# Flamingo gated block: the unturned half of the symmetric sum on VectorE, a router in column groups, a shared expert with stationary weights

### What does this kernel compute?

```python
def xattn(h, adj_raw, Wq, Wk, gamma_raw):          # h: context, adj_raw: layernorm(x)
    sim = einsum('bhnd,bhmd->bnm', Q, K) / (sqrt(d) * H)
    threshold = top_k(sim, 153)[0][:, :, -1:]
    A = sigmoid(sim) * (sim >= threshold)
    A = (A + swapaxes(A, -1, -2)) * 0.5            # the symmetric sum
    return (1 - gamma) * adj_raw + gamma * A

def ffn(x, ...):
    shared = silu(x @ shared_gate_w) * (x @ shared_up_w) @ shared_down_w
    top_val, top_idx = top_k(x @ router_w, 2)      # the router, 8 experts
    probs = zeros.at[top_idx].set(sigmoid(top_val))
    gate, up = split(einsum('etd,edf->etf', probs.T[:, :, None] * x, gate_up_w))
    return shared + einsum('eti,eid->etd', silu(gate) * up, down_w).sum(0)

x = x + tanh(g_xattn) * xattn(ctx, layernorm(x), Wq, Wk, gamma_raw)
x = x + tanh(g_ffn) * ffn(layernorm(x), ...)
```

### What was edited?

In batches 1 to 3 `turn_a` only transposes; the unturned half is added to the mixed x by VectorE straight from SBUF. Batch 0 stays as it was. The router's weights are held 32 columns wide (8 used, the rest zero), and each of the four row tiles goes to its own 32 output partitions, so that one transpose turns all logits. A shared job keeps weight blocks stationary and streams the tokens, so that its gate and up come out turned: `gate` writes hT directly, and `turn_h` with its copy is left out for these 16 jobs. Three semaphores that counted over the batches (`rows_out`, `payload_out`, `base_out`) become one for each batch, and the orders of the lists of all engines and of the loads and stores are new.

```diff
@@ VectorE, add_adjacency @@
                 dve.wait_ge(affine_out, RT * (b + 1))
+                if b:
+                    dve.wait_ge(masked, RT * (b + 1))
+                    for i in range(RT):
+                        V.scalar_tensor_tensor(xs[:, q, i], sim[:, b, i], c12[:, 1:2], xs[:, q, i], ALU.mult,
+                                               ALU.add).then_inc(own_added, 1)
                 for i in range(RT):
                     dve.wait_ge(at_ps, RT * b + i + 1)
+                    if b:
+                        dve.wait_ge(own_added, RT * (b - 1) + i + 1)
@@ TensorE, turn_a @@
-                TE.matmul(f_b[i % 2][:, :], ident[:, :], sim[:, b, i], start=False, stop=True,
-                          skip_group_check=True).then_inc(at_ps, 1)
+                if b == 0:
+                    mm = TE.matmul(f_b[i % 2][:, :], ident[:, :], sim[:, b, i], start=False, stop=True,
+                                   skip_group_check=True)
+                mm.then_inc(at_ps, 1)
@@ TensorE, route and turn_logits @@
                 for c in range(DC):
-                    mm = TE.matmul((x_b if b == 0 else f_b[0])[0:E, :], w_rt[:, c, :], xT[:, :, c, :],
-                                   start=(c == 0), stop=(c == DC - 1))
+                    for i in range(RT):
+                        mm = TE.matmul(bank[i * GRP:(i + 1) * GRP, 0:P], w_rt[:, c, :], xT[:, i, c, :],
+                                       start=(c == 0), stop=(c == DC - 1))
...
-                for i in range(RT):
-                    mm = TE.transpose((x_b if b == 0 else f_b[1])[:, i * E:(i + 1) * E], logitT[:, i * P:(i + 1) * P],
-                                      ident[0:E, 0:E])
+                mm = TE.transpose((x_b if b == 0 else f_b[1])[:, 0:P], logitT, ident[:, :])
@@ TensorE, up @@
+                if kind == "S":
+                    for f in range(F2 // P):
+                        for c in range(DC):
+                            mm = TE.matmul(g_b[j % 2][:, f * P:(f + 1) * P], w_shgu[:, c, f * P:(f + 1) * P],
+                                           xT[:, x_slot(j), c], start=(c == 0), stop=(c == DC - 1))
@@ VectorE, gate @@
-                    V.tensor_tensor(h[:, :], g_b[j % 2][:, I:F2], silu[:, :], ALU.mult).then_inc(h_ready, 1)
+                    if j >= 2:
+                        dve.wait_ge(y_ps, j - 1)
+                    V.tensor_tensor(hT[:, j % 2].rearrange("p c t -> p (c t)"), g_b[j % 2][:, I:F2], silu[:, :],
+                                    ALU.mult).then_inc(h_ready, 1)
@@ TensorE, part of the order @@
+            route(0)
+            check_search(1)
             up(1)
-            pe.wait_ge(qT_ready, 4)
-            turn_h(0)
-            sim_tile(3, 0)
-            up(2)
-            pe.wait_ge(x2t_done, 4)
-            check_search(1)
-            turn_h(1)
             down(0)
```

More of the change, by code:

```diff
@@ L299, in flamingo_gated_block @@
         scattered = sem("scattered")
-        rows_out = sem("rows_out")
-        payload_out = sem("payload_out")
-        base_out = sem("base_out")
+        rows_out = [sem(f"rows_out_{b}") for b in range(B)]
+        payload_out = [sem(f"payload_out_{b}") for b in range(B)]
+        base_out = [sem(f"base_out_{b}") for b in range(B)]
         dummy_out = sem("dummy_out")
@@ L405, in _ @@
             store_base(2)
+            store_base(3)
             store_payload(2)
-            store_base(3)
             store_rows(3)
             store_payload(3)
-            sp.wait_ge(rows_out, 16 * B)
-            sp.wait_ge(payload_out, 16 * B)
-            sp.wait_ge(base_out, 16 * B)
+            for b in range(B):
+                sp.wait_ge(rows_out[b], 16)
+                sp.wait_ge(payload_out[b], 16)
+                sp.wait_ge(base_out[b], 16)
             sp.wait_ge(dummy_out, 32)
@@ L464, in gather @@
                     pool.wait_ge(plan_ready, 1)
-                    pool.wait_ge(rows_out, 32)
-                    pool.wait_ge(payload_out, 32)
+                    for b in range(2):
+                        pool.wait_ge(rows_out[b], 16)
+                        pool.wait_ge(payload_out[b], 16)
                     pool.wait_ge(dummy_out, 32)
@@ L469, in gather @@
                     pool.wait_ge(plan_ready, 2)
-                    pool.wait_ge(rows_out, 16 * B)
-                    pool.wait_ge(payload_out, 16 * B)
+                    for b in range(2, B):
+                        pool.wait_ge(rows_out[b], 16)
+                        pool.wait_ge(payload_out[b], 16)
                 if t >= XG:
@@ L505, in _ @@
             shared(2)
+            shared(3)
             gather(0)
@@ L508, in _ @@
             gather(2)
-            shared(3)
+            gather(3)
+            gather(4)
+            shared(4)
             root_of_rows(2)
-            shared(4)
-            gather(3)
             spread(3)
             shared(5)
-            gather(4)
             shared(6)
-            root_of_mixed(2)
             shared(7)
             gather(5)
+            root_of_mixed(2)
+            scatter(0)
             gather(6)
             gather(7)
-            scatter(0)
             root_of_rows(3)
             scatter(1)
+            gather(8)
             scatter(2)
-            gather(8)
             scatter(3)
             shared(12)
-            root_of_mixed(3)
             shared(13)
@@ L535, in _ @@
             scatter(6)
+            shared(19)
             gather(9)
-            shared(19)
             shared(20)
@@ L671, in _ @@
             sim_of(0, 0)
+            sim_of(0, 1)
             turned_ctx(1)
-            sim_of(0, 1)
             sim_of(0, 2)
             sim_of(0, 3)
+            turned_ctx(2)
             turned_q(1)
-            turned_ctx(2)
             sign(0, 0)
+            turned_q(2)
+            sign(0, 1)
             sim_of(1, 0)
-            sign(0, 1)
+            sign(0, 2)
             sim_of(1, 1)
-            sign(0, 2)
+            sign(0, 3)
+            turned_ctx(3)
             sim_of(1, 2)
+            value(0, (0, 1))
             sim_of(1, 3)
[L685 to L691, removed]
             sim_of(2, 0)
             sim_of(2, 1)
+            affine(0)
+            value(0, (2, 3))
+            turned_q(3)
+            sim_of(2, 2)
+            sign(1, 0)
+            sim_of(2, 3)
             sign(1, 1)
-            sim_of(2, 2)
+            affine(1)
             sign(1, 2)
+            sign(1, 3)
+            sim_of(3, 0)
             normal(0, 0)
-            turned_q(3)
             normal(0, 1)
+            normal(0, 2)
             turned_x2(0, 0)
-            sim_of(2, 3)
-            normal(0, 2)
+            sim_of(3, 1)
+            normal(0, 3)
             turned_x2(0, 1)
-            normal(0, 3)
-            sign(1, 3)
             silu_of(0)
             turned_x2(0, 2)
+            turned_x2(0, 3)
+            value(1, (0, 1))
+            value(1, (2, 3))
             silu_of(1)
[L709 to L714, removed]
-            silu_of(2)
[L716 to L724, removed]
+            sign(2, 0)
+            turned_logits(0)
+            y_of(0)
+            silu_of(2)
+            probs(0)
             normal(1, 0)
@@ L732, in _ @@
             turned_x2(1, 3)
+            turned_logits(1)
+            sim_of(3, 2)
+            y_of(1)
+            value(2, (0, 1))
             sign(2, 1)
-            turned_logits(1)
-            probs(0)
+            probs(1)
+            silu_of(4)
             y_of(2)
-            sim_of(3, 2)
-            silu_of(4)
+            sign(2, 2)
             y_of(3)
-            probs(1)
             sim_of(3, 3)
-            turned_h(4)
+            sign(2, 3)
             silu_of(5)
-            sign(2, 2)
@@ L745, in _ @@
-            sign(2, 3)
+            silu_of(6)
             y_of(4)
-            silu_of(6)
-            turned_h(5)
+            y_of(5)
+            turned_rows(0)
             silu_of(7)
-            turned_rows(0)
-            value(2, (0, 1))
-            turned_h(6)
             turned_rows(1)
-            affine(2)
[L755 to L759, removed]
+            silu_of(8)
+            turned_rows(2)
+            value(2, (2, 3))
@@ L760, in _ @@
+            silu_of(9)
+            y_of(6)
+            affine(2)
             turned_h(8)
-            value(2, (2, 3))
-            y_of(6)
-            silu_of(10)
+            y_of(7)
             turned_rows(3)
             turned_h(9)
-            y_of(7)
-            turned_h(10)
[L768 to L774, removed]
+            y_of(8)
+            sign(3, 0)
@@ L775, in _ @@
+            silu_of(10)
+            y_of(9)
+            normal(2, 0)
+            normal(2, 1)
+            turned_x2(2, 0)
+            normal(2, 2)
+            turned_x2(2, 1)
+            normal(2, 3)
+            silu_of(11)
+            turned_h(10)
             sign(3, 1)
-            normal(2, 3)
-            turned_x2(2, 1)
+            silu_of(12)
             turned_x2(2, 2)
```

(179 more changed lines are left out.)

226 lines of the change are left out of this document (99 added, 127 removed).

### What did one profiled run look like?

One profiled execution on the slowest core, in us unless ns is written; L12 is line 12 of the kernel. 1 busy time (PEld: TensorE's weight loads), 2 busy tenths in 40 slices (PEclk: granted clock), 3 DMA queues, 4 the chain that ended last, 5 costly groups with the idle time before them and its releaser, 6 DMA issues.

```text
span 437.0 us, 4860 instructions
## 1 busy us (share of the span) xinstructions
PE 395.8 (91%) x1250; PEld 190.4 (44%) x1250; DVE 186.8 (43%) x711; ACT 184.1 (42%) x385; POOL 130.9 (30%) x122
## 2 busy tenths in 40 slices
PE   4907699999979999999999999999999999999980
PEld 2402354444445553455445444444544444444430
DVE  3899788589877668765162101111100111111000
ACT  2576369362556286263423333333333333323320
POOL 1110000010162153202223244444444443444221
PEclk9965989999989999999999999999999999999996
DMA  7999460144874085405716455555555555555332
GB/s 239 355 387 387 171 205 1 24 120 113 267 180 66 8 220 134 82 4 128 160 24 92 75 91 95 96 97 94 94 96 96 97 98 97 97 90 85 64 40 38
DMA packets 30466, 53.67 MB, mean 123 GB/s; under 512 B 4774, under 2 KB 8102, under 8 KB 30438
## 3 DMA queue, kind: packets, MB, share of 16 engines
q0 software_dynamic: 11040, 24.81, 33.1%
q1 hardware_dynamic: 19398, 28.53, 18.9%
HBM read 29.93 MB, written 23.40 MB: 122 GB/s over the span
## 4 chain that ended last, share of the span: by engine, by line
PE 80%; DVE 7%; DMA 6%; ACT 2%; issue 1%; SPq 1%; POOL 0%; POOLq 0%; ACTq 0%
PE gate_up L992 40%; PE down L1013 20%; PE turned_x L972 4%; PE front L903 3%; PE turned_h L1000 3%; PE front L917 2%; DMA out_dram<-y_sb,idx 2%; PE front L909 2%; DMA w_gu<-in_ctx_dram 2%; DVE ge_words L1313 1%; PE front L901 1%; DMA x_rows<-payl 1%; DMA xg<-x_rows,idx 1%; PE turned_h L886 1%; PE turned_x L917 1%
## 5 line engine op out<-in xcount | busy, mean ns | idle before, releaser
L992 PE MATMUL gate_up<-w_gu,xT 128*128 x312 | 141.0, 595 | 0.0
L491 POOL DMA_INDIRECT out_dram<-y_sb,idx x39 | 61.9, 1587 | 120.5 <-ACT y_sb L661 63.1
L1550 DVE SCALAR_TENSOR_TENSOR h<-gate_up,p_t,silu 128x256 f32<-128x256 f32 x39 | 18.9, 484 | 164.2 <-ACT silu L634 159.1
L992 PEld LDWEIGHTS gate_up<-w_gu,xT 128*128 128x128 f32 x312 | 56.9, 192 | 58.2 <-issue 58.2
L1013 PE MATMUL down<-w_dn,hT 128*128 x156 | 73.9, 596 | 0.9 <-ACT hT L643 0.9
L992 PE MATMUL gate_up<-w_shgu,xT 128*128 128x512 f32 x128 | 58.5, 600 | 0.0
L661 ACT ACTIVATE y_sb<-down,gates 128x512 f32<-128x512 f32 x55 | 37.7, 687 | 46.1 <-PE down L1013 38.5
L634 ACT ACTIVATE silu<-gate_up,p_t 128x256 f32<-128x256 f32 x39 | 18.5, 474 | 86.6 <-PE gate_up L992 86.6
L475 POOL DMA_INDIRECT xg<-x_rows,idx x39 | 39.7, 1019 | 34.6 <-DMA x_rows<-payl 18.1
L1013 PEld LDWEIGHTS down<-w_dn,hT 128*128 128x128 f32 x156 | 27.0, 190 | 24.4 <-issue 24.4
L992 PEld LDWEIGHTS gate_up<-w_shgu,xT 128*128 128x128 f32 x128 | 23.8, 193 | 25.8 <-issue 25.6
(11 more groups left out here) (175 smaller groups left out, 415.3 us busy)
## 6 DMA issues: line engine op xcount, KB each, us to landing
w_gu<-in_L_ffn_gate_up_w_dram SPq DMA_DIRECT2D x8, 1024.0 KB, 12.5
xs<-in_x_dram SPq DMA_DIRECT2D x4, 1024.0 KB, 7.7
w_dn<-in_L_ffn_down_w_dram SPq DMA_DIRECT2D x8, 512.0 KB, 12.7
out_dram<-xs SPq DMA_DIRECT2D x4, 1024.0 KB, 7.5
x_rows<-x SPq DMA_DIRECT2D x4, 1024.0 KB, 4.8
out_dram<-y_sb POOLq DMA_DIRECT2D x16, 256.0 KB, 4.1
w_gu<-in_ctx_dram SPq DMA_DIRECT2D x4, 256.0 KB, 8.2
xg<-x_rows,idx POOLq DMA_INDIRECT x39, 4.2
```

Source lines behind the costliest of these rows:

```text
L491: G.indirect_dma_start(out=out[0:2 * N, :] if t < EARLY else out[:, :], out_offset=bass.IndirectOffsetOnAxis(ap=idx[:, t:t + 1], axis=0), ...
L992: mm = TE.matmul(g_b[j % 2][:, :], xT[:, x_slot(j), c], w, start=(c == 0), stop=(c == DC - 1))
L1550: V.scalar_tensor_tensor(h[:, :], g_b[j % 2][:, I:F2], p_t[:, t % XG:t % XG + 1], silu[:, :], ALU.mult, ALU.mult).then_inc(h_ready, 1)
```

### How long did it take before?

| what | value |
|---|---|
| time, median of three runs | 440.01 us |
| the profiled execution: its own time | 438.85 us |
| the profiled execution: span | 437.0 us |
| granted TensorE clock, mean | 0.961 |
| TensorE busy | 395.8 us (91%), 1250 instructions |
| VectorE busy | 186.8 us (43%) |
| ScalarE busy | 184.1 us (42%) |
| GpSimd busy | 130.9 us (30%) |
| share of TensorE in the chain that ended last | 80% |

### What was predicted before the run?

It took TensorE to set the time for most of the run from about 60 us on. Savings of 12 us in batches 2 and 3 and 5 of 8 us early gave 440 - 17 = 423 us, range 412 to 435.

### Faster or slower?

The kernel now needs 4.8% less time.

The kernel with the change takes 418.71 us (median of 4, 416.51 to 419.43) against 439.5 us beside it: a ratio of 0.9515 (95% interval 0.9461 to 0.9569), some 21 us less. The profiled execution took 419.43 us, with a span of 417.7 us. Medians in this document leave out runs that took over 1.5% more than the fastest of the same kernel, one of four with the products put back (430.58 us) and one of ten with three hT buffers (443.88 us).

A forecast was written before the change was run, and what follows sets the result against it.

The forecast's parts named there:

- 12 us from batches 2 and 3: Batches 2 and 3 with their eight shared jobs: savings of 6.9 + 1.8 + 3.5 us, counted whole.
- 5 of 8 us from the early half: Early half, batch 1 included: 5 of 8 us saving counted, the rest allowed for added VectorE work and new orders.
- TensorE work taken out of a full stretch shortens the run: From about 60 us on: TensorE work removed where it is full shortens the run; in a loose stretch only partly.
- The stretch of 260 to 300 us: Evidence that TensorE sets the time for most of the run: it is busy 40.00 of 40 us there.
- a small uncertainty: New orders, named with the added VectorE work as why 5 of 8 us were counted in the early half.
- pure saving, two turns a job: Sixteen shared jobs: two turns of h removed from each, 0.22 us a job, 3.5 us off TensorE.
- The products: Batches 1 to 3: twelve unturned products off TensorE, 10.3 us; twelve VectorE additions of 0.75 us, 9 us, added.
- The router: Four batches: 3.53 us each falls to 1.5 to 2 with partly overlapping column groups, some 7 us saved.
- The strongest way to be slower: Shared gate and up: 128-column products cannot hide weight loads, 193 ns each, 42 us, about 453 us; slower overall 0.09.
- The 0.11 us apiece read off four transposes: Shared gate and up: 32 weight loads at 0.11 us are 3.5 us, so no change from 3.54 us.
- The split in time: Saving divided as 5 us from the early half and 12 us from batches 2 and 3.

### Why was the prediction right in its number, and where its reasoning failed?

The prediction was 423 us (412 to 435), as 440 less 17: 12 us from batches 2 and 3, counted whole because TensorE was full there, and 5 of 8 us from the early half. Measured were 418.7 us.

The main cause of the gain is removed TensorE work, in orders of the lists that let it count. With the unturned products and the old router both put back, but the new orders and the stationary shared weights kept, the kernel took 436.3 us: the two parts are worth 17.6 of the 21 us (15.7 by the ratios to the kernel before). With the same two parts in the orders of the kernel before it took 438.5 us, against 440.4 beside it: there they are worth 2. All three parts in those orders took 450.6 us, and 440.9 with a third buffer for the turned h: without the new orders the parts bring next to nothing, and the new orders with the shared expert's part but without the other two bring some 4 us (0.5 to 2.0% by the ratio). Under the new orders TensorE's idle time was 41.5 to 43.4 us whatever work stood in its list, and the write of the second plan, which lets the last 30 expert tiles start, came at 235.1 us with both parts put back and at 216.7 us in the kernel after. From that plan to the end it is 201.0 to 201.4 us in every kernel with the new orders and 203.5 to 204.0 us in every one with the old, so the time up to the second plan decides.

- **The step that failed: "TensorE work taken out of a full stretch shortens the run".** In the kernel before TensorE was busy 20 of 20 us in five of the nine 20-us windows from 60 to 240 us, and over 19 in three others. Yet the column-group router alone, some 10 us less work, left the time at 440.7 us in the old orders (440.55 beside it). What was removed turned into waits. In batch 1 the logits were turned 2.2 us sooner, VectorE took the picks 0.4 us later, and TensorE stood 2.3 us for them; behind that one matmul took 2.02 us in place of 1.08, with the granted clock at its lower level, 0.50 in place of 1.00. In 160 to 180 us, a window that had been full, TensorE was busy 17.74 us. The products alone left the time at 440.3 us: TensorE waited 6.6 us for VectorE's additions. The stretch of 260 to 300 us that was quoted as evidence lies behind the second plan, and TensorE is as full there after the change.
- **The new orders were counted as a small uncertainty.** They are the condition of the gain. That they make the step true, as TensorE's idle time hardly moves under them, was not in the reasoning, so that the number came out near is in part luck. All three parts in the old orders were slower than the kernel before, a case that the prediction did not have among its ways to be slower.
- **The shared expert was counted as pure saving, two turns a job.** `gate` on VectorE now writes hT, the two-buffer tile of the turned h, directly, and with that the wait for a free buffer moves from ScalarE to VectorE. In the old orders it held VectorE for 19.7 us in five places; with a third hT buffer the kernel took 440.9 us in place of 450.6. In the kernel after 8.6 us of it are left between 120 and 260 us. What this part is worth by itself under the new orders was not measured.
- **The products.** Twelve of 0.86 us, 10.3 us, were foreseen; putting them back raised TensorE's busy time by 10.1 us and the time by 7.8 us. The additions cost VectorE 8.2 us (9 foreseen), but it no longer waits 7.5 us for the product on TensorE, which was not seen.
- **The router was mis-sized.** 1.5 to 2 us a batch was the estimate, 1.01 us the measurement; putting it back cost 9.2 us, where 7 had been counted.
- **The strongest way to be slower fell.** Weight loads of 128 columns were to take 193 ns each, 42 us in all. 512 of them took 58.3 us, 114 ns apiece, and the shared gate and up products 60.0 us against 58.5. The 0.11 us apiece read off four transposes was the right row.
- **The split in time was near.** The first expert rows are turned at 117.2 us in place of 122.7, 5.5 us sooner (5 foreseen), and from there to the end it is 13.8 us shorter (12 foreseen). Of the 13.8, 2.9 us lie behind the second plan; what brings them is not shown.

What stays open: which lists of the new orders matter, as all were exchanged together in these runs. And whether the new orders carry the two parts without the stationary shared weights: under the new orders these weights were in every run.

### What carries over to other kernels?

A full engine is not proof that it sets the time: where several in-order engines pass a batch round, work taken off one can turn into waiting for the others, as it did here until the lists were arranged anew; so look for the event that the end keeps a nearly fixed distance to (here the second plan), and ask what moves that. A part that lets an engine write straight into a shared buffer also hands it the wait for that buffer; put it on an engine whose list can stand still, or give the buffer one more copy (here worth 9.75 us in the old orders). Change the work and the orders together, and measure both mixed cases before giving either the credit.

### What did the runs show of the hardware?

Four column groups of 32 columns ran almost side by side. One line's instructions of after (weight loads and products of the router of batches 1 to 3; ns min/median/max, first and last start):

```profile
L913 PEld LDWEIGHTS front<-xT,w_rt x96: 106/110/110, 90.0 to 198.0; 128*32 128x32 f32 x96
L913 PE MATMUL front<-xT,w_rt x96: 272/273/297, 90.0 to 198.1; 128*32 128x128 f32 x96
```

Each instruction is 273 ns long, about as long as those of the full array with 128 columns of moving data (277 ns), but 32 of them pass in 1.01 us, 0.032 us apiece, where full ones of that size pass at 0.11 us (3.57 us for 32). That is a factor of 3.5 out of 4. The Trainium skill, "TensorEngine Tiling (Array Packing)", in its section on theoretical speedup, gives up to 4 for a dimension of 32 or less; the trace agrees, with 3.5.

Weight loads of 128 float32 columns kept pace with products of 128 columns, at 0.11 us each, though a single load is 192 ns long in the rows: they overlap. The Trainium skill, "TensorE: Matmul & The Clock Gate", in its section on LDWEIGHTS, puts a load at the number of its columns over 1.2 in ns, 107 for 128; the measured pace of 114 ns apiece lies 7% above that.

The kernel after is faster although its TensorE clock is lower in the window from 40 to 60 us; from 20 to 40 us it is higher, 0.76 against 0.60. Its window from 40 to 60 us:

```profile
40.00:60.00 20.00, 10.91 (x30) 5.27 (x30) 18.86 (x65) 11.29 (x25) 2.01 (x2) 0.67 0.36 136
```

TensorE is busy 10.91 of 20 us at a granted clock of 0.67 (0.50, its lower level of 1.2 GHz, from 40 to 45 and from 55 to 60 us), against 14.38 us at 0.80 before, and in the 20 us ahead of it TensorE was busy 9.86 us. VectorE is busy 18.86 of 20 us there; that it sets the pace in this window was not tested.
